# Layer 0 of a four-layer graph network: one gathered tile per body fetched row by row through a side buffer, and the window rows of a group loaded by one DMA

**Trace summary.** How to read it: one execution, slowest core, us unless ns; L and a number is a source line. 1 busy time by engine, 2 the same in 40 slices (tenths; PEclk the granted TensorE clock), 3 DMA queues, 4 the chain that set the end, 5 groups by cost and what they waited for, 6 DMA issues and landing times.

```text
span 8235.2 us, 195696 instructions
## 1 busy us (share of the span) xinstructions
PE 6107.1 (74%) x30456; PEld 5012.4 (61%) x30456; DVE 3854.5 (47%) x16201; ACT 1747.0 (21%) x5956; POOL 6100.7 (74%) x6414
## 2 busy tenths in 40 slices
PE   5777777777666666666656666666669999999999
PEld 4666666666555555555544444444447888888887
DVE  7777777777633333333333333333334444444444
ACT  5333333333200000000001111111112222222222
POOL 6777777777477777777777777777777777777776
PEclk7555555555555555555555555555555555555555
DMA  4222222222322222222222222222222222222222
GB/s 115 68 68 68 67 68 68 68 68 68 83 66 65 65 65 65 65 65 65 65 62 72 72 72 72 72 72 72 72 69 76 79 79 79 80 79 80 79 79 72
DMA packets 568918, 594.14 MB, mean 72 GB/s; under 512 B 266347, under 2 KB 450713, under 8 KB 567994
## 3 DMA queue, kind: packets, MB, share of 16 engines
q0 software_dynamic: 204544, 419.14, 18.5%
q1 hardware_dynamic: 260218, 119.82, 5.9%
q10 hardware_dynamic: 103232, 47.35, 2.3%
HBM read 524.23 MB, written 61.32 MB: 71 GB/s over the span
## 4 chain that ended last, share of the span: by engine, by line
PE 30%; POOL 25%; issue 19%; SPq 11%; DVE 6%; DMA 5%; DVEq 2%; ACT 1%; POOLq 0%; ACTq 0%
PE bank L1451 30%; POOL ring L1020 25%; SPq L345 7%; DMA ring<-h_table,idx 4%; SPq L341 1%; SPq L1036 1%; SPq L389 1%; DVEq L309 1%; DVE U L562 1%; DVE U L561 1%; DMA idx<-in_src_cols 0%; DMA U<-u_table 0%; DVE U L587 0%; DVE U L585 0%; PE bank L1454 0%
## 5 line engine op out<-in xcount | busy, mean ns | idle before, releaser
L1020 POOL DMA_INDIRECT ring<-h_table,idx x4780 | 4557.1, 953 | 1545.8 <-issue 1431.9
L1451 PE MATMUL bank<-S,ring 128*128 128x32 f32 x12896 | 3076.6, 403 | 453.3 <-DMA ring<-h_table,idx 287.3
L1451 PEld LDWEIGHTS bank<-S,ring 128*128 128x128 f32 x12896 | 2870.9, 328 | 782.0 <-issue 722.2
L1020 POOL DMA_INDIRECT ring<-a_table,idx x1612 | 1532.9, 951 | 513.3 <-issue 512.1
L1350 ACT ACTIVATE U<-U,eps_c 64x1 f32<-64x1 f32 x606 | 178.4, 294 | 3474.3 <-DVE U L842 3216.9
L1451 PE MATMUL bank<-S,CD 64*128 64x128 f32 x3224 | 834.8, 438 | 10.4 <-DMA S<-b_table 8.9
L1451 PE MATMUL bank<-S,ones 128*1 128x32 f32 x3224 | 235.6, 237 | 733.1 <-DMA ring<-h_table,idx 691.7
L1451 PEld LDWEIGHTS bank<-S,CD 64*128 64x128 f32 x3224 | 717.2, 325 | 89.9 <-issue 76.8
L1304 ACT ACTIVATE U<-U 128x139 f32<-128x139 f32 x1612 | 492.7, 307 | 823.9 <-DVE U L562 815.4
L1451 PEld LDWEIGHTS bank<-S,ones 128*1 128x1 f32 x3224 | 173.7, 101 | 776.2 <-issue 776.0
L523 DVE TENSOR_TENSOR S<-iota,dloc 128x128 f32<-128x128 f32 (+1 forms) x1612 | 467.3, 290 | 320.8 <-issue 306.4
(11 more groups left out here) (216 smaller groups left out, 6630.7 us busy)
## 6 DMA issues: line engine op xcount, KB each, us to landing
ring<-h_table SPq DMA_DIRECT2D x5376, 0.5 KB
ring<-h_table,idx POOLq DMA_INDIRECT x4780
ring<-h_table ACTq DMA_DIRECT2D x1792, 0.5 KB
CD<-in_ea_rows SPq DMA_DIRECT2D x403, 64.0 KB
ring<-a_table,idx POOLq DMA_INDIRECT x1612
U<-u_table SPq DMA_DIRECT2D x1209, 8.7 KB
xh_table<-U ACTq DMA_DIRECT2D x202, 64.0 KB
U<-xh_table SPq DMA_DIRECT2D x202, 64.0 KB
```

Source lines behind the costliest of these rows:

```text
L1020: g.indirect_dma_start(out=ring[0:n, c, j, :], out_offset=None, in_=tables[l][:, :], in_offset=bass.IndirectOffsetOnAxis(ap=idx[0:n, p, k: ...
L1451: return nc.tensor.matmul(to, l_, r_, start=start, stop=stop)
```

**Timings so far.**

| what | value |
|---|---|
| median of three executions | 8239.8 us (8232.25 to 8240.7) |
| profiled execution | 8237.16 us, its span 8235.2 us |
| PE, PEld, DVE busy | 6107.1, 5012.4, 3854.5 us |
| ACT, POOL busy | 1747.0, 6100.7 us |
| gathers from the node tables of layers 0 to 2 | 4,780, mean 953 ns |
| one activation of a score, and its read of the sum | 307 ns and 186 ns, 1,612 of each |
| first product in VectorE, 128x256 | 415 ns, 806 of them |

**Task.**

```
h = relu(layernorm(x))
q = h @ Wq.T + bq;  k = (h @ Wk.T + bk)[src] + e;  v = (h @ Wv.T + bv)[src] + e;  e = edge_attr_10 @ We.T
alpha = (q[dst] * k).sum(-1) / sqrt(128)
w     = exp(alpha - segment_max(alpha)[dst]);  w = w / segment_sum(w, dst)[dst]
x     = x + batchnorm(relu(segment_sum(v * w[:, None], dst) + h @ Wskip.T + bskip))
```

**Patch.** In layer 0, in each of bodies 1 to 28, tile 3 of group 6 is left out of GpSimd's gathers. SyncE fetches 80 of its rows in five lots of 16 (behind its window loads of groups 6, 8, 10, 12 of the body before and group 0 of its own), and ScalarE fetches 48 in six lots of 8 (behind the scores of groups 9, 11, 13, 0, 2 and 3). The rows go to a buffer of their own, `side`. Behind the score of group 4 ScalarE waits until they have landed and until the sums of the last group 6 are done, and copies `side` (128x128 fp32) to the ring; VectorE waits for that copy before it multiplies group 6. Besides, the three u-row DMAs of every group become one with the same rows and places. Layers 1 to 3 are as before.

```diff
-ROWS, RC, RJ = (1, 2), 6, 3
+ROWS, RC, RJ = (0, 1, 2), 6, 3
+SP_ROWS0, SP_AT0 = 16, (6, 8, 10, 12, 14)
+ACT_ROWS0, ACT_AT0 = 8, (9, 11, 13, 14, 16, 17)
+ACT_FROM0, TAKE_AT = SP_ROWS0 * len(SP_AT0), BODY + RC - 2
...
         def fetch_rows(eng, k, l, at):
+            to = ring[:, RC, RJ, :] if l else side
...
-                eng.dma_start(ring[r:r + 1, RC, RJ, :], tables[l][bass.ds(reg, 1), :]).then_inc(rows_landed[l], 16)
+                eng.dma_start(to[r:r + 1, :], tables[l][bass.ds(reg, 1), :]).then_inc(rows_landed[l], 16)
...
# VectorE, multiply
-                        eng.wait_ge(gathered[c % BODY], 16 * TB * (i + c // BODY + 1))
+                        eng.wait_ge(gathered[c % BODY], landed(0, c % BODY, i + c // BODY))
+                    if c % BODY == RC and not (isinstance(i, int) and i + c // BODY == 0):
+                        eng.wait_ge(taken, i + c // BODY + 1)
...
# SyncE
+                def rows0(i, c):
+                    part = SP_AT0.index(c)
+                    fetch_rows(eng, 0, 0, range(part * SP_ROWS0, (part + 1) * SP_ROWS0))
...
-                                for a in range(STACK):
-                                    load(win[a * W:(a + 1) * W, c % 2, w, :], u_table[bass.ds(regs[w], W), a * UC:(a + 3 // STACK) * UC], uw_in[c % 2])
+                                load(win[0:STACK * W, c % 2, w, :],
+                                     u_table[bass.ds(regs[w], W), :].rearrange("w (a f) -> a w f", a=STACK), uw_in[c % 2])
+                            if c + BODY in SP_AT0 and not (isinstance(i, int) and i == 0):
+                                rows0(i, c + BODY)
+                            if c == 1 and more:
+                                row_indices(eng, "sp", 0, i + 1, range(0, ACT_FROM0))
+                            if c in SP_AT0 and more:
+                                if c == SP_AT0[0]:
+                                    if isinstance(i, int) and i == 0:
+                                        eng.wait_ge(h_stored, 16 * NC)
+                                    eng.wait_ge(row_idx["sp"], 16 * (i + 2))
+                                    eng.wait_ge(taken, i + 1)
+                                rows0(i + 1, c)
...
# ScalarE, called behind the score of group c
+                def rows0(i, c):
+                    if c == PIECE:
+                        row_indices(eng, "act", 1, i + 1, range(ACT_FROM0, P))
+                    if c in ACT_AT0:
+                        if c == ACT_AT0[0]:
+                            if isinstance(i, int) and i == 0:
+                                eng.wait_ge(h_stored, 16 * NC)
+                            when(row_idx["act"], 16 * (i + 2), eng, "act")
+                            when(taken, i + 1, eng, "act")
+                        at = ACT_FROM0 + ACT_AT0.index(c) * ACT_ROWS0
+                        fetch_rows(eng, 1, 0, range(at, at + ACT_ROWS0))
+                    if c == TAKE_AT:
+                        when(rows_landed[0], 16 * (P * (i + 1) + 1), eng, "act")
+                        when(mm[0], after(i * BODY + RC + 1), eng, "act")
+                        a.copy(ring[:, RC, RJ, :], side[:, :]).then_inc(taken, 1)
```

More of the change, by code:

```diff
@@ L55 @@
 BASES = (7, 2, 3, 4)
-ROWS, RC, RJ = (1, 2), 6, 3
+ROWS, RC, RJ = (0, 1, 2), 6, 3
+SP_ROWS0, SP_AT0 = 16, (6, 8, 10, 12, 14)
+ACT_ROWS0, ACT_AT0 = 8, (9, 11, 13, 14, 16, 17)
+ACT_FROM0, TAKE_AT = SP_ROWS0 * len(SP_AT0), BODY + RC - 2
+assert ACT_FROM0 + ACT_ROWS0 * len(ACT_AT0) == P
 SP_ROWS, ACT_ROWS = 16, 8
@@ L132, in program @@
         row_i = sb("row_i", [1, 2, P], i32)
+        side = sb("side", [P, F])
         dloc = sb("dloc", [P, NT + 2 * TB])
@@ L268, in program @@
         rows_landed = {l: sem(f"rows_landed{l}") for l in ROWS}
+        taken = sem("side_taken")
         ea_in = [sem(f"ea_in{k}") for k in range(2)]
@@ L1240, in _ @@
             eng.sem_inc(row_idx["act"], 16)
+            eng.sem_inc(taken, 1)
             def spread(l, c):
@@ L1320, in layer0 @@
                             score(i, c)
+                        if not (isinstance(i, int) and i == FULL):
+                            rows0(i, c)
                         if weighed is not None and k == 1:
@@ L1520, in run @@
                 OH, win, STACK = windows(W)
-                U_LOADS = NW * STACK
+                U_LOADS = NW
                 def transpose(n, c):
```

**Predicted.** GpSimd's gathers were taken to bound layer 0. Removing 28 x 1.25 = 35 us leaves 8205 us; with a few us expected to be lost, the forecast was 8209 us, range 8198 to 8256.

**Effect.** Run time went up by 6.5%.

The changed kernel takes 8769.9 us (8767.42 to 8773.38, four executions) against 8239.4 us, the median of four executions too: a ratio of 1.0646, with a 95% interval of 1.0633 to 1.0658. It is 6.5% slower, where 8209 us were forecast. The profiled execution has a span of 8765.6 us against 8235.2 us.

A forecast was written before the change was run, and what follows sets the result against it.

The forecast's parts named there:

- GpSimd's gathers bound layer 0 before: Layer 0: GpSimd makes one gather per 1.26 us and loses only 19.5 us of 1200 to waits for TensorE.
- one gather less in 28 bodies saves 35 us: Layer 0: one gather of 1.25 us leaves each of 28 bodies, so 35 us go and 8205 us remain.
- SyncE's lots fit, as it has idle stretches: Layer 0, SyncE: five lots with register loads, near 39 us, fit into the 69 us left of a body.
- a window up to 8 us late still comes with its gather: Layer 0, SyncE: a window that comes up to 8 us later still comes with the gather of its group.
- the danger lies in ScalarE's 48 fetches, which break its alternation with VectorE: Layer 0: ScalarE's lots hit the score and product alternation more often; body 71.5 us, 8282 us at worst; slower 0.22.

**Why the prediction was wrong.**

The forecast was 8209 us, 0.4% faster; the measured time is 8769.9 us, 6.5% slower. The main cause is that SyncE's queue has no room for 80 row fetches in a body of layer 0 (14 groups, 56 gathered tiles). They come in five lots of 16, and they hold back the window loads, the DMAs that bring the target rows of each group. So TensorE expands these rows to edges late, and GpSimd waits for ring places. With these 80 fetches left out the kernel took 8320.56 us instead of 8769.9 us; with ScalarE's 48 left out instead it took 8713.88 us.

- **That GpSimd's gathers bound layer 0 before: right.** GpSimd made a gather per 1.26 us and waited for TensorE 19.5 us of 1200. The single window DMA alone, which spares only SyncE's time, moved nothing: 8238.83 against 8237.91 us.
- **That one gather less in 28 bodies saves 35 us: right in kind, too large.** With the gather gone, the copy of the side buffer kept and no rows fetched the kernel took 8214.56 us, 23 us less. Of 1.25 us a body 0.8 us came. In that run a gather lasts 912.02 / 946 = 0.964 us on average against 909.75 / 953 = 0.955 us before, and 55 times 0.009 us is 0.5 us a body, which has the size of what is missing. Why a gather became longer was not tried.
- **That SyncE's lots fit, as it has idle stretches: wrong, and this is the step that failed.** The cost of the lots was about right, 39 us a body forecast and 40 us measured (8.1 us a lot). What the queue already did is missing from the sum, as if it were nothing. Its waits in the trace of before come to 477.0 of 1200 us, so of a body of 70.6 us it had 28 us free, and 42.5 us were taken. 42.5 + 40 = 82.5 us does not fit into 69 us. Merging the three window DMAs takes the 42.5 us down to 37.2 us (567.3 us of waits when it is done alone), which still leaves 77 us. Measured are 80.1 us of work and 9.2 us of waits, a body of 89.4 us. Most of the 3 us between 77 and 80.1 us pass at the return of SyncE's loop, which takes 2.3 us longer with its row fetches (told below).
- **That a window up to 8 us late still comes with its gather: wrong.** TensorE's waits for window rows rose from 130.1 to 419.5 us of 1200, and VectorE stopped waiting for gathers. A window may be loaded only one group ahead, so a queue that is behind has no stock to live on. TensorE started such an expansion 3.0 to 3.2 us after its window load was issued, and waited up to 7.2 us.
- **That the danger lies in ScalarE's 48 fetches, which break its alternation with VectorE: right that it is there, wrong in rank and size.** The forecast counted 66 to 70 us for a body with these fetches, and 71.5 us (8282 us, beyond its own range) at the worst. With them and without SyncE's a body took 73.7 us and the kernel 8320.56 us, 106 us more than with neither, which is more than the whole gain of 23 us. So the change would have been slower even with a free SyncE. In the full change they are worth only 56 us, as they hide in part behind SyncE.
- **Handshakes.** SyncE waits 40.2 us of 1200, 3.0 us a body, for the copy of the side buffer before it may start the next tile's rows. With all rows left out and the copy kept the kernel was faster than before, so the copy is no cause of its own; it is one of the waits that a full queue cannot make up. Nor do rows that land late hold anything up: in the changed kernel no wait of ScalarE for them appears in this stretch.

Is it the queue's total time, or the length of a single hold? Mostly the total. The same 80 rows in lots of 8, which halves each hold, took 8734.29 us, 36 us less; the waits fell by 4.8 us a body, but ten lots took the queue 3.0 us more than five. Three window DMAs in place of one took 8807.95 us, 38 us more, where 5.3 us of added work a body (148 us in all) would cost the full sum if nothing gave way; the waits shrank from 9.2 to 5.9 us a body. These two were single executions on a chip where the kernel before took some 5 us longer. The waits that are left are 3.0 us a body for the copy and 6.2 us for TensorE in the changed kernel, 3.0 and 1.4 us with lots of 8. What each of them costs by itself stays open.

**What to carry to other kernels.**

Before work is moved to a queue that only issues DMAs, add up what it does: the span of the stage less the waits of that queue, not the few issue lines, which hide register loads and gaps. Here 42.5 us of a 70.6 us body were taken on an engine that shows no busy time at all, and a gather worth 1.25 us was traded for 40 us of it. An engine off the critical path has a budget, its waits; once the new work is larger, its waits go to the others, here through a window load that is only one group ahead.

**What the runs showed of the hardware.**

Merging three DMAs of 32 rows into one of 96 rows saves less on the issuing queue than the count suggests. One took 0.316 us to issue, and the merged one 0.802 us, so 0.95 us became 0.80 us. With the register operations between them the three took 1.32 us from the first start to the last end:

```profile
1031.35 1.32 SPq L1036 DMA_DIRECT2D U<-u_table  x3
```

The load of the window's base into a register became longer at the same time, 0.271 to 0.439 us, with no other edit:

```profile
L1036 SPq DMA_DIRECT2D U<-u_table x714: 315/316/630, 603.3 to 1797.7; - x179
L309 SPq TENSOR_LOAD <-base_i x238: 265/271/442, 602.5 to 1796.0; - x119
```

(before: shortest, median, longest ns in 600 to 1800 us)

```profile
L1036 SPq DMA_DIRECT2D U<-u_table x238: 789/802/834, 603.4 to 1799.4; - x119
L309 SPq TENSOR_LOAD <-base_i x238: 429/439/469, 602.5 to 1798.5; - x119
```

(with the merged DMA alone). So 0.52 us saved less 0.17 us lost is 0.35 us a group, and a body's queue time fell from 42.5 to 37.2 us, 0.38 us a group. Why the register load became longer was not tried.

The row fetches also lengthen the loop bodies of the queues. The packets of the instruction queue were 892 in the kernel before, 891 without any row fetch in layer 0, 1024 with either engine's and 1158 with both. In the changed kernel some 4 us pass on SyncE, without a wait, between the last index load of a body and the first window load of the next (4.20 us from 1041.39 to 1045.59 us), and the chain that ended last has 2.79 us of them as issue, time in which the queue waited for nothing that the profile shows. With all row fetches left out it is 1.7 us:

```profile
1041.73 0.37 SPq L1046 DMA_DIRECT2D idx<-in_src_cols  x1
1043.85 2.88 SPq L1046 DMA_DIRECT2D U<-u_table  x2
```

With SyncE's fetches alone it is 4.0 us, and with ScalarE's alone 4.1 us, of which 2.4 us are a wait for TensorE, so 1.7 us again. The 2.3 us a body more thus come with the fetches in SyncE's own loop. The Trainium skill (Runtime: NRT & Kernel Launch, Instruction fetch mechanics) says that a taken branch to code outside the small window an engine holds must first fetch it. The gap and the packet counts fit that; no run lengthens the code without adding fetches, so that this is the cause is not shown.
